# Second layer norm rebuilt: row sums from the residual addition, squares and rounding on ScalarE, spectra split by batch

## The chip, the cores and the metric

The kernel runs on one core of a Trainium2 chip. The core has five engines with queues of their own: TensorE (PE, matrix products, with weight loads as PEld), VectorE (DVE), ScalarE (ACT), GpSimd (POOL) and SyncE (SP, here only DMA issues). They meet through semaphores that are written out by hand. The metric is the device time of one execution in microseconds (us), the median of several runs.

## The reference

One transformer layer on x and a context, both 4 batches of 512 rows of 256, f32. First an autocorrelation cross-attention with 16 heads of 16, then a feed-forward block with quantised activations and ternary weights:

```python
x = x + xattn(layernorm(x), ctx, ctx, ...)
x = x + ffn(layernorm(x), ...)

def autocorr(queries, keys, values):
    q, k, v = project(queries), project(keys), project(values)
    corr = irfft(rfft(q) * conj(rfft(k)), n=L).mean(over the 16 columns of a head)
    weights, delays = top_k(corr, 6)          # per batch and head
    out = sum over the six of softmax(weights) * v shifted by its delay
    return out @ Wo.T + bo

def bitlinear(x, w, b):                        # rmsnorm, rows rounded to int8 range
    return act_quant(rmsnorm(x)) @ weight_quant(w).T + b
ffn = bitlinear(gelu(bitlinear(x, w1, b1)), w2, b2)
```

## The kernel before

A batch is four tiles of 128 rows. In the first half (to about 80 us) PE turns each batch's context and normalised x into spectra by DFT matrices, projects them there, and DVE multiplies q and k (`multiply`). Two batches at a time (g = 0, 1) DVE picks six delays (`choose`), makes the softmax weights (`weigh`), PE turns the weights g (`turn_g`) and transforms them (`spectrum_g`), and `copy_g_spectrum` (L858 to L869) leaves `g_re`, `g_im`, `g_rx`.

Around the change, for each batch n: the output spectrum is v's spectrum times that of g. DVE makes its real part (`out_re_products`, `out_re`: L883, L884, L891) and POOL its imaginary part (L1162, L1163, L1170), both into one buffer `out_f`. PE takes it back to the signal in two halves of 128 columns (`inverse`, L458, 16 passes a batch in all); ACT copies the even part out (`inverse_copy`, L641), DVE adds and subtracts the odd part (`inverse_out`, L897, L898); PE multiplies by Wo (`project`, L469); DVE adds the residual (`add_residual`, L905, two instructions of 512 elements a row).

Second norm and rounding of a batch: DVE takes `bn_stats` and `bn_aggr` (L910, L919), ACT centres with the mean (`centre`, L649), POOL makes the reciprocal root mean square from the variance (`x_rms`, L1192 to L1198), DVE takes the rows' largest magnitude (`row_max`, L924) and its reciprocal, scales and rounds to int16 (`quantise_x`, L945) and casts to bf16 (L950, the tile `xq`). POOL makes bias parts (`aug_parts`), and PE turns both (`turn_x`, L482, L484) into the banks that `down` sums in later; ACT copies them to SBUF (`copy_x`, L656, L657).

In the feed-forward half a tile goes: PE `up` (L518, L520), ACT `gelu` (L683) and `square` (L691), DVE `hidden_max` (L1035), `h_inverse`, `quantise_h` (L1046), `whole_h` (L1054), PE `turn_h` (L529), ACT `copy_h` (L698), PE `down` (L538), DVE `finish` (L1061), which adds to the residual. `finish` runs three tiles behind `hidden_max`, `down` four tiles behind `up`. PE waits for all eight `copy_x` counts ahead of its first `down`. Every engine's order is its program's order; `keep_busy` puts products of zeros on PE (L338).

Of the kernel before, what the change touches and what calls it, by code (L numbers as in the profile page):

```python
# [45 lines left out]
NPART = 6  # L46
B_SEG = 16
EPS = 1e-5
ABSENT = -3.0e38
X_LEAST = EPS * EPS  # L50
# [46 lines left out]
def build(nc, x, ctx, wq_t, wkv_t, wo_t, bq, bkv, bo, w1_t, b1, w2_t, b2, c_forward, c_signal, c_eye, c_parts, out):  # L97
    es = ExitStack()
    with es:
# [28 lines left out]
        mv2 = sb("mv2", [P, 2, NA, 2])  # L128
        mv = mv2[:, 0]
# [20 lines left out]
        chosen = sb("chosen", [GR, L])  # L150
        gsum = sb("gsum", [GR, 1])
# [8 lines left out]
        out_f = sb("out_f", [P, 2, 2, D])  # L160
# [13 lines left out]
        xinv = sb("xinv", [P, NA])  # L174
        xv = sb("xv", [P, NA])
# [72 lines left out]

        def rows(g):

            return slice(g * GR, (g + 1) * GR)

        s = {}
        for name in ("c_fwd_in", "wq_in", "wkv_in", "bias_in", "late_in", "b1_in", "b1_step", "b1_made", "s_full_made", "s_hi_made", "s_part_made", "s_mid_made", "aug_made", "aug_cleared", "w1_in", "w2_in", "x_in0", "x_in1", "x_in2", "x_in3", "c_in0", "c_in1", "c_in2", "c_in3",
# [5 lines left out]
                     "rest_made", "exp_made", "mask_made", "gsum_made", "grec_made", "g_made", "g_t_done", "g_t_copied",  # L260
                     "g_sum_made", "gs_made", "g_f_done", "g_f_copied", "g_ready",
                     "m_ab", "out_re_made", "m_cd", "out_im_made", "at_done", "pm_copied", "at_used",
                     "stats2_made", "mv2_made", "xc_made", "xmax_made", "xv_made", "xve_made", "xr_made", "xinv_made", "xdeq_made", "xround", "xq_made", "b2_added0", "b2_added1", "b2_added2", "b2_added3",
# [59 lines left out]
        def _(pe):  # L323
# [123 lines left out]
            def inverse(n, c):  # L447

                if c == 0:
                    pe.wait_ge(s["out_re_made"], n + 1)  # L450
                    pe.wait_ge(s["out_im_made"], n + 1)
# [4 lines left out]
                for ft in range(4):  # L456
                    fam, part = divmod(ft, 2)
                    mm = pe.matmul(psum[:, I_BANKS + c, fam * D:(fam + 1) * D], out_f[:, fam, part, c * P:(c + 1) * P],  # L458
# [34 lines left out]
            inverse(1, 0)  # L493
            inverse(1, 1)
            turn_g(1)
            keep_busy(X_BANKS, 4)
            spectrum_g(1)
            project(1, 0)
            project(1, 1)
            pe.wait_ge(s["consts"], 3)  # L500
            for n in (2, 3):
                inverse(n, 0)
                inverse(n, 1)
                keep_busy(M_BANKS[1], 5)
                project(n, 0)
                project(n, 1)
                turn_x(n - 2)
# [67 lines left out]
        def _(act):  # L575
# [67 lines left out]
            def centre(n):  # L643

                act.wait_ge(s["mv2_made"], n + 1)
                if n > 1:
                    act.wait_ge(s["xround"], n - 1)
                for a in range(NA):
                    ins = act.activation(xc[:, n % 2, a, :], res[:, n, a, :], ACT.Identity, bias=mv2[:, n % 2, a, 0:1], scale=-1.0)  # L649
                ins.then_inc(s["xc_made"], 1)  # L650


# [11 lines left out]
            inverse_copy(1, 0)  # L664
            inverse_copy(1, 1)
            copy_g(1)
# [8 lines left out]
            copy_x(1)  # L675
# [24 lines left out]
            for m in (0, 1):  # L700
                for j in range(NA):
# [21 lines left out]
        def _(dve):  # L723
# [47 lines left out]
            dve.memset(eps2[:], EPS * EPS)  # L771
# [3 lines left out]
            dve.memset(xc_and_least[:, :, :, D:D + 1], X_LEAST).then_inc(s["consts"], 1)  # L775
# [39 lines left out]
            def choose(g):  # L815
# [17 lines left out]
                dve.match_replace(rest[:], top[:], corr[:], -1.0e38).then_inc(s["rest_made"], 1)  # L833
# [449 lines left out]
```

## Time and profile before

| | |
|---|---|
| median of 3 runs | 181.99 us (181.75 to 182.73) |
| profiled execution | 182.84 us, span in the trace 180.8 us |
| PE / PEld busy | 159.7 us (88%) / 107.1 us (59%) |
| DVE busy | 149.8 us (83%) |
| ACT / POOL busy | 89.7 us (50%) / 83.9 us (46%) |
| chain that ended last | PE 25%, DVE 24%, issue 7%, POOL 1% of the span |

Busy is the time in which an engine ran instructions; overlapping matmul records make PE's busy time look fuller than PE's work is. The chain that ended last is followed back from the last instruction, at each step to what released it. The span is the traced part of the execution; the rest of its time lies before and after.

### The profile page before, as it was taken

How to read it: one execution, taken by the hardware profiler on the slowest of the kernel's cores; microseconds unless marked ns; L12 is line 12 of the kernel's file. 1: busy time of each engine (PE TensorE's matmuls, PEld its weight loads, DVE VectorE, ACT ScalarE, POOL GpSimd, SP SyncE). 2: the span in 40 equal slices, each digit the busy share in tenths (PEclk: the TensorE clock that was granted, in tenths of full speed). 3: DMA queues.
4: the chain of work that ended last, by engine and by line, in shares of the span. 5: the costliest groups of instructions: out<-in, count | busy, mean ns of one | idle time of the engine just before them, and what ended most of it. 6: DMA issues, size and time to landing. Idle time of an engine off the chain costs nothing.

```text
span 180.8 us, 2886 instructions
## 1 busy us (share of the span) xinstructions
PE 159.7 (88%) x869; PEld 107.1 (59%) x877; DVE 149.8 (83%) x347; ACT 89.7 (50%) x158; POOL 83.9 (46%) x150
## 2 busy tenths in 40 slices
PE   7989889998999998999994977993799999999943
PEld 2635667657655956576873755670456766555632
DVE  1537299999299996999979999779997999999992
ACT  3136615548722441211510521519449999999821
POOL 6030899754440003932009827071985654454430
PEclk9999999999999999999999999999589999999999
DMA  5999989080474000000000001616447101111012
GB/s 191 319 289 391 359 289 190 3 116 0 64 107 61 5 0 0 0 0 5 2 0 0 0 0 29 91 29 87 64 59 115 58 29 58 44 45 62 29 58 87
DMA packets 14128, 15.07 MB, mean 83 GB/s; under 512 B 1186, under 2 KB 13347, under 8 KB 14116
## 3 DMA queue, kind: packets, MB, share of 16 engines
q1 hardware_dynamic: 9892, 10.73, 17.9%
q0 software_dynamic: 4224, 4.19, 15.8%
q8 instruction: 6, 0.10, 0.2%
q14 instruction: 6, 0.05, 0.1%
HBM read 8.61 MB, written 2.10 MB: 59 GB/s over the span
## 4 chain that ended last, share of the span: by engine, by line
PE 25%; DVE 24%; issue 7%; POOL 1%; DVEq 1%; ACT 0%; POOLq 0%
PE psum L469 4%; PE psum L458 4%; DVE c_f L1046 4%; PE psum L518 4%; PE psum L538 3%; DVE res L1061 2%; DVE hmax L1035 2%; DVE stats L910 2%; PE psum L520 2%; PE psum L338 2%; PE psum L529 2%; DVE prod_sum L763 1%; DVE xmax L924 1%; DVE m_b L884 1%; DVE out_f L891 1%
## 5 line engine op out<-in xcount | busy, mean ns | idle before, releaser
L390 PE MATMUL psum<-wkv,c_f 128*128 128x512 f32 x64 | 29.0, 598 | 0.8 <-ACT c_f L580 0.8
L1035 DVE TENSOR_REDUCE hmax<-wf 128x1 f32<-128x1025 f32 x16 | 19.4, 1211 | 0.7 <-ACT wf L683 0.7
L390 PEld LDWEIGHTS psum<-wkv,c_f 128*128 128x128 f32 x64 | 11.8, 190 | 13.7 <-issue 12.4
L683 ACT ACTIVATE wf<-psum,xdeq 128x1024 f32<-128x1024 f32 x16 | 17.6, 1101 | 1.3 <-PE psum L520 1.3
L599 ACT COPY kv_f<-psum 128x512 f32<-128x512 f32 x16 | 9.1, 582 | 18.4 <-PE psum L390 18.4
L691 ACT ACTIVATE x_f<-wf 128x1024 f32<-128x1024 f32 x16 | 16.9, 1056 | 0.0
L458 PE MATMUL psum<-to_signal,out_f 128*128 128x256 f32 x64 | 14.6, 382 | 2.4 <-POOL out_f L1170 2.4
L518 PE MATMUL psum<-w1q,xq_t 128*128 128x512 bf16 x59 | 16.2, 392 | 0.5 <-issue 0.3
L538 PE MATMUL psum<-w2q,kv_f 128*128 128x256 bf16 x128 | 16.4, 273 | 0.0
L469 PE MATMUL psum<-wo,out_t 128*128 128x256 f32 x64 | 14.9, 386 | 1.3 <-DVE out_t L898 1.3
L403 PE MATMUL psum<-wq,x_f 128*128 128x256 f32 x64 | 15.1, 381 | 0.8 <-ACT x_f L580 0.8
L403 PEld LDWEIGHTS psum<-wq,x_f 128*128 128x128 f32 x64 | 12.0, 190 | 4.8 <-issue 3.5
L538 PEld LDWEIGHTS psum<-w2q,kv_f 128*128 128x128 bf16 x128 | 12.3, 98 | 4.0
L458 PEld LDWEIGHTS psum<-to_signal,out_f 128*128 128x128 f32 x64 | 12.0, 190 | 4.5 <-issue 2.8
L469 PEld LDWEIGHTS psum<-wo,out_t 128*128 128x128 f32 x64 | 11.8, 190 | 4.1 <-DVE out_t L898 2.3
L1122 POOL TENSOR_TENSOR kv_f<-kv_f,bkv_dc 1x512 f32<-1x512 f32 x4 | 5.2, 1307 | 18.9 <-ACT kv_f L599 18.9
L529 PE MATMUL psum<-eye,kv_f 128*128 128x128 bf16 x128 | 9.9, 220 | 3.5 <-DVE kv_f L1054 3.2
L698 ACT COPY kv_f<-psum 128x512 int32<-128x512 int32 x16 | 9.2, 577 | 7.2 <-PE psum L529 7.0
L1046 DVE TENSOR_SCALAR c_f<-wf,hinv 128x1024 int16<-128x1024 f32 x16 | 12.0, 753 | 0.6
L338 PE MATMUL psum<-zeros 128*128 128x512 bf16 x32 | 11.1, 498 | 1.5 <-DVE zeros L767 1.2
L1162 POOL TENSOR_TENSOR m_c<-kv_f,g_rx 128x512 f32<-128x512 f32 x4 | 5.1, 1286 | 14.5 <-DVE g_im L869 14.4
L529 PEld LDWEIGHTS psum<-eye,kv_f 128*128 128x128 bf16 x128 | 7.6, 98 | 6.9 <-DVE kv_f L1054 5.8
(164 smaller groups left out, 351.0 us busy)
## 6 DMA issues: line engine op xcount, KB each, us to landing
ctx_in<-in_ctx SPq DMA_DIRECT2D x4, 512.0 KB, 5.1
res<-in_x SPq DMA_DIRECT2D x4, 512.0 KB, 6.5
res<-bo_all POOLq DMA_DIRECT2D x4, 512.0 KB, 5.2
res<-b_all POOLq DMA_DIRECT2D x4, 512.0 KB, 5.9
out<-res SPq DMA_DIRECT2D x16, 128.0 KB, 1.7
wf<-in_w_t SPq DMA_DIRECT2D x1, 1024.0 KB, 8.3
wf<-in_w_t SPq DMA_DIRECT2D x2, 512.0 KB, 9.7
wkv<-in_wkv_t SPq DMA_DIRECT2D x1, 512.0 KB, 7.5
```

The source lines that it names most:

```text
L338: pe.matmul(bank(b), zeros[:, 0:P], zeros[:], start=True, stop=True)
L390: mm = pe.matmul(bank(K_BANKS + ft), c_f[:, c, ft * P:(ft + 1) * P], wkv[:, c, :], start=(c == 0), stop=(c == NC - 1))
L403: mm = pe.matmul(psum[:, Q_BANKS + fam, part * D:(part + 1) * D], x_f[:, c, ft * P:(ft + 1) * P], wq[:, c, :], start=(c == 0), stop=(c == ...
L458: mm = pe.matmul(psum[:, I_BANKS + c, fam * D:(fam + 1) * D], out_f[:, fam, part, c * P:(c + 1) * P], to_signal[:, ft, :], start=(ft == 0) ...
L469: mm = pe.matmul(psum[:, O_BANKS + half, k * D:(k + 1) * D], out_t[:, c, SLOT[a], :], wo[:, c, :], start=(c == 0), stop=(c == NC - 1))
L518: pe.matmul(dst, xq_t[:, m, j, c, :], w1q[:, c, cols], start=(c == 0), stop=False)
L529: mm = pe.transpose(t_bank(j % 2)[:, k * P:(k + 1) * P], hq[:, j % 2, k * P:(k + 1) * P], eye16[:])
L538: mm = pe.matmul(psum[:, Y_BANKS + j % 2, 0:D], hq_t[:, j % 2, k, :], w2q[:, k, :], start=(k == 0), stop=(k == NK - 1))
L683: act.activation(hid[j], hb, ACT.Gelu, scale=xdeq[:, m, j:j + 1]).then_inc(s["hid_made"], 1)
L691: act.activation(hsquare, hid[j], ACT.Square, scale=FF ** -0.5, accum_out=hss[:, j:j + 1]).then_inc(s["hss_made"], 1)
L1035: dve.tensor_reduce(hmax[:, j:j + 1], hid_and_least[j], AX.X, ALU.max, apply_absolute_value=True).then_inc(s["hmax_made"], 1)
L1046: dve.tensor_scalar(hround[:, j % 2, :], hid[j], hinv[:, j:j + 1], 127.0, ALU.mult, ALU.mult).then_inc(s["hround"], 1)
```

## The change

The output spectrum of a batch is no longer split by real and imaginary part but by batch: POOL makes all six instructions for batches 0, 1 and 3 (`out_spectrum`), DVE those of batch 2 in two halves of columns (`out_spectrum_halves`, twelve instructions of 256 elements a row), and `out_f` has two buffers. `weigh` makes mask, product and sum in one instruction, and the division by the sum goes into the matrix with which PE turns g (`g_diag`); `turn_g(1)` stands between the halves of `inverse(1)`. The residual addition gives row sums (four instructions of 256 elements). ACT centres with them (256 times the centred value, negated), squares with a sum, and rounds (`round_x`). In PE's order, `up(0,0)` stands ahead of `project(3)`, and the turns of batches 0, 1 and 3 move; ACT's and DVE's orders follow.

```diff
@@ PE
-                    mm = pe.transpose(psum[:, G_BANKS[g], a * GR:(a + 1) * GR], chosen[:, a * P:(a + 1) * P], eye[0:GR, 0:GR])
+                    mm = pe.matmul(psum[:, G_BANKS[g], a * GR:(a + 1) * GR], chosen[:, a * P:(a + 1) * P], g_diag[:],
+                                   start=True, stop=True)
@@ inverse
-                if c == 0:
-                    pe.wait_ge(s["out_re_made"], n + 1)
-                    pe.wait_ge(s["out_im_made"], n + 1)
+                if n == FIRST_LATE:
+                    pe.wait_ge(s["out_half_made"], 2 * c + 2)
+                elif c == 0:
+                    pe.wait_ge(s["out_re_made"], by_pool(n))
+                    pe.wait_ge(s["out_im_made"], by_pool(n))
@@ order
             inverse(1, 0)
+            turn_g(1)
             inverse(1, 1)
-            turn_g(1)
-            keep_busy(X_BANKS, 4)
             spectrum_g(1)
             project(1, 0)
             project(1, 1)
+            inverse(2, 0)
+            inverse(2, 1)
+            keep_busy(X_BANKS, 5)
+            project(2, 0)
+            project(2, 1)
             pe.wait_ge(s["consts"], 3)
-            for n in (2, 3):
-                inverse(n, 0)
-                inverse(n, 1)
-                keep_busy(M_BANKS[1], 5)
-                project(n, 0)
-                project(n, 1)
-                turn_x(n - 2)
...
+            inverse(3, 0)
+            inverse(3, 1)
+            turn_x(0)
+            up(0, 0)
+            project(3, 0)
+            project(3, 1)
+            turn_x(1)
...
-                    up(m, j)
+                    if t:
+                        up(m, j)
                     if t == 1:
                         turn_x(2)
                     if t == 2:
                         keep_busy(T_BANKS + 1, 9)
                         turn_h(0, TURNED)
+                    if t == 3:
                         turn_x(3)
@@ ACT
+            def square_x(n):
+                act.wait_ge(s["xc_made"], n + 1)
+                if n > 1:
+                    act.wait_ge(s["xv_made"], n - 1)
+                for a in range(NA):
+                    ins = act.activation(xn[:, a, :], xc[:, n % 2, a, :], ACT.Square, scale=D ** -0.5, accum_out=xss[:, n % 2, a:a + 1])
+                ins.then_inc(s["xss_made"], 1)
+
+            def round_x(n):
+                act.wait_ge(s["xscale_made"], n + 1)
+                if n:
+                    act.wait_ge(s["xq_made"], n)
+                for a in range(NA):
+                    ins = act.activation(xround[:, a, :], xc[:, n % 2, a, :], ACT.Identity, scale=xscale[:, a:a + 1])
+                ins.then_inc(s["xround"], 1)
...
             centre(0)
+            square_x(0)
             inverse_copy(2, 0)
             inverse_copy(2, 1)
             centre(1)
-            copy_x(0)
+            round_x(0)
+            square_x(1)
             inverse_copy(3, 0)
             inverse_copy(3, 1)
             centre(2)
-            copy_x(1)
+            copy_x(0)
+            round_x(1)
+            square_x(2)
...
                     if t == 0:
+                        copy_x(1)
+                        round_x(2)
+                        square(0, 0)
                         centre(3)
                     if t == 1:
+                        square_x(3)
                         copy_x(2)
-                    square(m, j)
-                    if t == 2:
+                        square(0, 1)
+                        round_x(3)
+                    if t > 1:
+                        square(m, j)
+                    if t == 3:
                         copy_x(3)
@@ DVE
-                dve.tensor_tensor(rest[:, 0:L], corr[:, 0:L], rest[:, 0:L], ALU.not_equal).then_inc(s["mask_made"], 1)
-                dve.tensor_tensor_reduce(out=expd[:], in0=expd[:], in1=rest[:, 0:L], scale=1.0, scalar=0.0,
-                                         op0=ALU.mult, op1=ALU.add, accum_out=gsum[:]).then_inc(s["gsum_made"], 1)
+                dve.scalar_tensor_tensor(chosen[:], rest[:, 0:L], TAKEN, expd[:], ALU.is_le, ALU.mult,
+                                         accum_out=gsum[:]).then_inc(s["gsum_made"], 1)
...
-                dve.tensor_scalar(chosen[:], expd[:], grec[:, 0:1], None, ALU.mult).then_inc(s["g_made"], 1)
+                dve.tensor_scalar(g_diag[:], eye[0:GR, 0:GR], grec[:, 0:1], None, ALU.mult).then_inc(s["g_made"], 1)
...
+            def out_spectrum_halves(n):
...
+                for c in range(NC):
+                    h = slice(c * H // NC, (c + 1) * H // NC)
+                    cols = slice(c * P, (c + 1) * P)
+                    dve.tensor_tensor(m[0][:, :, h], v[0][:, :, h], g_r[:, :, h], ALU.mult)
+                    dve.tensor_tensor(m[1][:, :, h], v[1][:, :, h], g_i[:, :, h], ALU.mult).then_inc(s["m_half_made"], 1)
+                    dve.tensor_tensor(m[2][:, :, h], v[1][:, :, h], g_x[:, :, h], ALU.mult)
+                    dve.tensor_tensor(m[3][:, :, h], v[0][:, :, h], g_i[:, :, h], ALU.mult).then_inc(s["m_half_made"], 1)
+                    dve.wait_ge(s["m_half_made"], 2 * c + 1)
+                    dve.tensor_tensor(out_f[:, n % 2, :, 0, cols], m_halves[:, 0, :, cols], m_halves[:, 1, :, cols],
+                                      ALU.subtract).then_inc(s["out_half_made"], 1)
...
-                x1 = res[:, n, 2 * half:2 * half + 2, :].rearrange("p a d -> p (a d)")
-                dve.tensor_tensor(x1, x1, bank(O_BANKS + half), ALU.add).then_inc(s["at_used"], 1)
+                for k in range(2):
+                    a = 2 * half + k
+                    ins = dve.tensor_tensor_reduce(out=res[:, n, a, :], in0=res[:, n, a, :], in1=psum[:, O_BANKS + half, k * D:(k + 1) * D],
+                                                   scale=1.0, scalar=0.0, op0=ALU.add, op1=ALU.add, accum_out=row_sum[:, n % 2, a:a + 1])
+                ins.then_inc(s["at_used"], 1)
...
+            dve.wait_ge(s["late_in"], LATE)
             weigh(0)
-            dve.wait_ge(s["late_in"], LATE)
...
-            out_re_products(2)
-            out_re(2)
-            stats2(0)
-            mean_var2(0)
-            for n in (2, 3):
...
+            out_spectrum_halves(FIRST_LATE)
+            add_residual(1, 0)
+            add_residual(1, 1)
+            inverse_out(2, 0)
+            row_max(0)
+            inverse_out(2, 1)
+            x_scales(0)
+            x_deq(0)
+            row_max(1)
+            x_scales(1)
+            whole_x(0)
+            add_residual(2, 0)
+            add_residual(2, 1)
+            inverse_out(3, 0)
+            inverse_out(3, 1)
+            x_deq(1)
             row_max(2)
-            x_inverse(2)
-            quantise_x(2)
-            x_deq(2)
+            x_scales(2)
+            whole_x(1)
...
+                    t = NA * m + j
                     hidden_max(m, j)
+                    if t == 0:
+                        add_residual(3, 0)
+                        add_residual(3, 1)
+                        x_deq(2)
...
-                    if (m, j) == (0, 0):
+                    if t == 0:
+                        whole_x(2)
+                    if t == 1:
                         row_max(3)
-                        x_inverse(3)
-                        quantise_x(3)
+                        x_scales(3)
                         x_deq(3)
+                    if t == 2:
+                        whole_x(3)
@@ POOL
+            out_spectrum(0)
+            pool.wait_ge(s["cross_made"], 4 * NG)
+            out_spectrum(1)
             x_rms(0)
-            out_im_products(3)
-            out_im(3)
+            pool.wait_ge(s["out_half_made"], 2 * NC)
+            out_spectrum(3)
             aug_parts(0)
             add_b2(0)
             x_rms(1)
...
+            h_deq(0, 0)
             x_rms(3)
-            h_deq(0, 0)
+            h_deq(0, 1)
             aug_parts(3)
             add_b2(3)
```

`x_scales` is `row_max`'s reciprocal and a multiplication by -127 (four elements a row); `whole_x` is the cast to bf16 (L950) alone.

## Rows read from the trace of the kernel before

**Rows 1.** DVE in order of time: start us, us, engine, line, operation.

```profile
123.67 0.18 DVE L928 RECIPROCAL xinv<-xmax 128x4 f32<-128x4 f32 x1
...
131.87 1.19 DVE L1035 TENSOR_REDUCE hmax<-wf 128x1 f32<-128x1025 f32 x1
...
134.52 1.20 DVE L1035 TENSOR_REDUCE hmax<-wf 128x1 f32<-128x1025 f32 x1
...
139.29 0.48 DVE L1061 SCALAR_TENSOR_TENSOR res<-psum,hdeq,res 128x256 f32<-128x256 f32 x1 [0.22 <-PE psum L538]
...
141.01 1.21 DVE L1035 TENSOR_REDUCE hmax<-wf 128x1 f32<-128x1025 f32 x1
...
143.85 1.22 DVE L1035 TENSOR_REDUCE hmax<-wf 128x1 f32<-128x1025 f32 x1
```

**Rows 2.** The chain that ended last, 87 to 108 us: start us, us, what.

```profile
87.33 3.45 PE psum L458 x16
90.78 0.36 PE psum L425 x4
...
91.30 0.81 PE psum L338 x3
...
94.42 0.09 DVE g_im L869
...
98.16 1.33 DVE stats L910 x4
...
99.88 1.18 DVE res L905 x2
...
102.91 1.11 DVE xmax L924
...
105.07 0.33 DVE out_t L898
...
107.33 1.06 DVE xround L945 x4
```

**Rows 3.** POOL in order of time.

```profile
71.87 1.47 POOL L1162 TENSOR_TENSOR m_c<-kv_f,g_rx 128x512 f32<-128x512 f32 x1 [2.77 <-DVE g_im L869]
...
76.56 1.06 POOL L1162 TENSOR_TENSOR m_c<-kv_f,g_rx 128x512 f32<-128x512 f32 x1
...
81.65 1.28 POOL L1170 TENSOR_TENSOR out_f<-m_c,m_d 128x512 f32<-128x512 f32 x1 [3.01 <-PE psum L458]
...
100.53 1.03 POOL L1198 TENSOR_TENSOR xr<-xve,half_neg 128x4 f32<-128x4 f32 x1
```

**Rows 4.** PE in order of time; brackets: idle before, released by.

```profile
77.54 3.62 PE L458 MATMUL psum<-to_signal,out_f 128*128 128x256 f32 x16
81.77 1.91 PE L416 MATMUL psum<-to_signal,cross 128*32 128x256 f32 x8 [0.61 <-DVE cross L813]
...
99.56 3.69 PE L458 MATMUL psum<-to_signal,out_f 128*128 128x256 f32 x16 [2.42 <-POOL out_f L1170]
...
127.17 1.03 PE L482 MATMUL psum<-eye,xq 128*128 128x128 bf16 x8 [3.76 <-POOL aug L1210]
```

**Rows 5.** ACT in order of time, first tiles of the second half.

```profile
123.16 1.69 ACT L649 ACTIVATE xc_and_least<-res,mv 128x256 f32<-128x256 f32 x4
124.76 1.04 ACT L691 ACTIVATE x_f<-wf 128x1024 f32<-128x1024 f32 x1
...
125.80 1.09 ACT L683 ACTIVATE wf<-psum,xdeq 128x1024 f32<-128x1024 f32 x1
...
129.02 0.57 ACT L657 COPY xq_t<-psum 128x512 int32<-128x512 int32 x1
```

**Rows 6.** The page's forty slices of the span, granted TensorE clock.

```profile
PEclk9999999999999999999999999999589999999999
```

**Rows 7.** PE in half-microsecond stretches: us, busy (instructions), granted clock, DMA.

```profile
125.50:126.00 0.50, 0.00 (x0) 0.73 0.00 0
...
132.50:133.00 0.50, 0.50 (x4) 0.94 0.01 0
```

More of the change, by code:

```diff
@@ L46 @@
 NPART = 6
+FIRST_LATE = NB // NG
 B_SEG = 16
@@ L457, in inverse @@
                     fam, part = divmod(ft, 2)
-                    mm = pe.matmul(psum[:, I_BANKS + c, fam * D:(fam + 1) * D], out_f[:, fam, part, c * P:(c + 1) * P],
+                    mm = pe.matmul(psum[:, I_BANKS + c, fam * D:(fam + 1) * D], out_f[:, n % 2, fam, part, c * P:(c + 1) * P],
                                    to_signal[:, ft, :], start=(ft == 0), stop=(ft == 3))
@@ L886, in out_re @@
-            def out_re(n):
-                dve.wait_ge(s["m_ab"], n + 1)
-                if n:
-                    dve.wait_ge(s["at_done"], n * 4 - 2)
-                dve.tensor_tensor(out_f[:, :, 0, :], m_a[:], m_b[:], ALU.subtract).then_inc(s["out_re_made"], 1)
+            def out_spectrum_halves(n):
+                dve.wait_ge(s["g_ready"], n // (NB // NG) * 3 + 3)
+                dve.wait_ge(s["at_done"], n * 4 - 6)
+                v = [by_heads(kv_f[:, n, part:part + 3:2, D:2 * D]) for part in range(2)]
+                g_r, g_i, g_x = [g[:, :, bass.ds(n * H, H)].unsqueeze(3).broadcast_to([P, 2, H, DK]) for g in (g_re, g_im, g_rx)]
+                m = [by_heads(m_halves[:, k]) for k in range(4)]
+                for c in range(NC):
[8 more added lines that the diff above has]
+                                      ALU.subtract).then_inc(s["out_half_made"], 1)
+                    dve.wait_ge(s["m_half_made"], 2 * c + 2)
+                    dve.tensor_tensor(out_f[:, n % 2, :, 1, cols], m_halves[:, 2, :, cols], m_halves[:, 3, :, cols],
+                                      ALU.add).then_inc(s["out_half_made"], 1)
@@ L903, in add_residual @@
                     dve.wait_ge(s[f"res_made{n}"], 16)
-                x1 = res[:, n, 2 * half:2 * half + 2, :].rearrange("p a d -> p (a d)")
-                dve.tensor_tensor(x1, x1, bank(O_BANKS + half), ALU.add).then_inc(s["at_used"], 1)
-            def stats2(n):
-                dve.wait_ge(s["at_used"], n * 4 + 4)
-                for a in range(NA):
-                    ins = dve.bn_stats(stats[:, a, :], res[:, n, a, :])
-                ins.then_inc(s["stats2_made"], 1)
-            def mean_var2(n):
-                dve.wait_ge(s["stats2_made"], n + 1)
-                if n > 1:
-                    dve.wait_ge(s["xv_made"], n - 1)
-                    dve.wait_ge(s["xc_made"], n - 1)
-                for a in range(NA):
-                    ins = dve.bn_aggr(mv2[:, n % 2, a, :], stats[:, a, :])
-                ins.then_inc(s["mv2_made"], 1)
+                    if n > 1:
+                        dve.wait_ge(s["xc_made"], n - 1)
+                for k in range(2):
[3 more added lines that the diff above has]
+                ins.then_inc(s["at_used"], 1)
             def row_max(n):
@@ L937, in x_deq, with whole_x @@
                 dve.reciprocal(s_full[:], xdeq[:, n]).then_inc(s["s_full_made"], 1)
-            def quantise_x(n):
-                dve.wait_ge(s["xinv_made"], n + 1)
-                if n:
-                    dve.wait_ge(s["xq_made"], n)
-                for a in range(NA):
-                    ins = dve.tensor_scalar(xround[:, a, :], xc[:, n % 2, a, :], xinv[:, a:a + 1], -127.0, ALU.mult, ALU.mult)
-                ins.then_inc(s["xround"], 1)
+            def whole_x(n):
                 dve.wait_ge(s["xround"], n + 1)
@@ L1234, in _ @@
             add_b2(2)
+            h_deq(0, 0)
             x_rms(3)
-            h_deq(0, 0)
+            h_deq(0, 1)
             aug_parts(3)
             add_b2(3)
-            for m in (0, 1):
-                for j in range(NA):
-                    if (m, j) != (0, 0):
-                        h_deq(m, j)
+            for t in range(2, 2 * NA):
+                h_deq(t // NA, t % NA)
             with pool.Fori(2, NB) as m:
```

103 lines of the change are left out of this document (40 added, 63 removed).

## The prediction

> **What bounds the kernel now.** I read the slices of the page first (PE and DVE both busy nearly everywhere, PE's granted clock full everywhere but in two slices from 127 us on [rows 6]), then the chain of waits, then each engine in order of time. From the fifth tile of the second half on, DVE sets the pace: `hidden_max` starts at 141.01 and again at 143.85, 2.84 us apart with no idle time between [rows 1], twelve tiles long. So what the change is worth is when that fifth `hidden_max` starts. The instruction that decides it is `finish` of the first tile at 139.29, which has just waited 0.22 us for PE's first `down` [rows 1]; 1.72 us later the fifth tile begins. Further up the chain runs through PE and DVE in turn [rows 2], with one clear hole: PE idles 2.42 us before `inverse(2)` at 99.56 because the sum on POOL is late [rows 4].
>
> **The change part by part.** I carry one clock through the new order, in microseconds of this trace.
>
> *g and the first spectra.* DVE loses two of batches 0 and 1's products, sums and the mask. What it gains there is not the end: POOL now makes all six instructions of a batch's spectrum. It started at 71.87 [rows 3]; four products at 1.06 and two sums at 1.28, uncontended [rows 3], end at 78.7, so `inverse(0)` starts 1.1 later than its 77.54 [rows 4]. Back come the 0.61 that `correlate(1)` waited for DVE [rows 4] and the filler before `spectrum_g(1)`, 0.81 or more [rows 2]. The turn of g becomes a true f32 product, two passes for each of the four transposes that took 0.36 [rows 2]: between 0 and 0.8 more, I take 0.4, twice the row. The copy of g and its folding stand behind `inverse(1,1)`, half of a 3.45 block [rows 2]. Net about 0: g is ready at 94.5 as now [rows 2], give or take 0.8. `weigh(1)` may stand behind one POOL sum (up to 1.28), but PE only needs it 0.8 later than it would then be done; its cover is `inverse(1,0)`. The moved wait for the late constants costs nothing: `correlate(0)`, which `choose(0)` follows, waits for the same four transfers.
>
> *Batch 2's spectrum in halves on DVE.* Twelve instructions of 256 elements at 0.33 [rows 2]: 4.0. End 98.5; before, the POOL sum released `inverse(2)` at 99.56 [rows 4]. `project(1)`, moved ahead of nothing, covers the first half and most of the second, so PE's 2.42 hole closes.
>
> Here POOL's `x_rms(0)` runs beside DVE. POOL's product at 71.87 met DVE's products of the same batch and took 1.47, where the same shape took 1.06 at 76.56 [rows 3]; so two-input instructions of the two engines hold each other up. The long operation of `x_rms` takes 1.03 [rows 3], so its price here lies between 0 and 1.0; it works on four elements of a row, so I take 0.1. The Trainium skill, "SBUF — State Buffer", section "Who interferes with whom", says the port pair that GpSimd shares with VectorE is an exclusive lock, held for the whole instruction. The stretched product agrees with that (0.41 over); for a four-element instruction no row here shows it, and by that rule the sum below would be 1.0 higher.
>
> *Residual and norm.* Per batch DVE loses 1.33 of `bn_stats` [rows 2] and the aggregation. Each 512-element addition (0.59 [rows 2]) becomes two of 256 with a sum: the trace has no such row; it is at least 0.33 and hardly more than 0.59 each; I take 0.42, nearest the 256-element row plus a read. ACT gets four squares and four roundings of 256 elements per batch. Four centrings take 1.60 from start to next start [rows 5]; I price the roundings alike (bounds 1.06, what DVE needed for four [rows 2], and 2.3, four times the 0.57 of a 512-wide copy [rows 5]), the squares at 1.85 within 1.6 and 2.3.
>
> *Down to the last projection.* After 98.5 DVE does four additions (1.7), `inverse_out(2,0)` (0.66), `row_max(0)` (1.11) and `inverse_out(2,1)` (0.66 and its end 0.1) [rows 2]: 102.7. PE: `project(2)` and `inverse(3)`, 16 f32 passes each, 3.55 (between the 3.45 and 3.69 of [rows 2, 4]): 109.9. POOL's spectrum 3 (six instructions from 98.5, ready 105.3) is covered by `project(2)`. ACT: last inverse copy 0.4, `centre(2)` 1.6, then `copy_x(0)`, 0.85 with its 0.57 second part [rows 5]: 112.8. `up(0,0)` waits for it and now stands ahead of `project(3)`: six 512-wide passes, 1.35 by the filler's 0.2 to 0.27 each [rows 2]; `project(3)` 3.55; `turn_x(1)` twelve 128-wide passes, 0.8 (eight took 1.03 at half clock [rows 4]): 118.6.
>
> *The first tiles, where ACT now does the norm.* ACT from 118.6: `copy_x(1)` 0.75, `round_x(2)` 1.6, a square 1.04, `centre(3)` 1.6, `gelu(0,1)` 1.1 [rows 5]: 124.8. The squares of batch 2 are before that, under PE's `project(3)`; without this cover they would cost up to 1.85. DVE: tile 1, 2.65 (131.87 to 134.52 [rows 1]), `row_max(3)` and two tiny steps of about 0.2 (0.18 [rows 1]): 129.0. ACT: `round_x(3)` 1.6 and `gelu(0,2)` 1.1: 131.8. DVE: tile 2, 2.65, and `whole_x(3)` 0.4: 134.85, where it was done ahead of 131.87 before. On POOL's queue, `aug_parts(3)` now stands behind `h_deq(0,1)` and its square; it ends near 131 and is covered by that. The `add_b2` transfers go out behind it as before and are first needed by `finish`, each some 10 us later at least.
>
> Now the new wait. `turn_x(3)` needs that; behind it on PE's queue stand `turn_h` of the second tile, `up(1,0)` and the first `down`. `copy_h(1)` on ACT waits for `turn_h`, and behind it stand a square and `copy_x(3)`, whose end the first `down` awaits, because both use the same banks. And `finish` of the first tile on DVE awaits `down`, with the fourth tile's quantisation and the fifth `hidden_max` queued behind it. PE has had nothing to do since about 128.6. In the trace PE idled 3.76 us before `turn_x(2)` at 127.17 [rows 4], and its granted clock was 0.73 at 125.5 and came back only at 132.5 (0.94) [rows 7], half (1.2 of 2.4 GHz) between. A 6 us hole should do the same: `turn_x(3)` 1.55 and `turn_h` 1.03, then ACT 0.5 + 1.04 + 0.85, `down` 1.04 (eight passes twice as wide as those that took 1.03 at half clock), 0.3 for handoffs: `finish` at 141.15. Plus 1.72: the fifth `hidden_max` at 142.9 instead of 141.01.
>
> **Sum.** +1.9 us. The profiled execution took 182.84 with a span of 180.8; the median shown is 181.99, so I put the sum on the median: 183.9.
>
> **The rivals.** A change within 0.5% (0.9 us) cannot be told from none here.
>
> A. *The clock stays full* over PE's hole. Then `turn_x(3)` and `turn_h` take 0.8 and 0.5, the sum is +0.6, 182.6. For it: the 2.42 us hole at 99.56 is as long as what preceded the fall, and the slices show no fall there [rows 6]. Against it: this hole is more than twice as long.
>
> B. *The batch-3 turn stops being what `finish` waits for*; the other side. Place: the first `down`. If `xq` of batch 3 is written by 133.0 with a half clock, or by 134.3 with a full one, the result is a tie; every microsecond earlier is a microsecond won, down to DVE going straight on from its fourth tile, -3.0 (179.0). For it: 40 us of terms lead to my 134.85, and roundings at DVE's price would take 1.0 off. Against it: no term is above a row by more than some tenths. With 2 us off and full clock, 180.5.
>
> C. *An earlier fall of the clock.* PE also idles 2.1 us before `up(0,0)` (110.8 to 112.8). If the clock falls there, `up(0,0)` and some of `project(3)` run at half: +1.35 and about +1.2, 186.4. Against it: the 2.42 hole, after which the clock was full [rows 4, 6].
>
> D. *DVE is held by POOL or pays more for sums.* If POOL's 1.03 operation holds DVE's products for its whole length [rows 3], +1.0; additions at 0.59 each add 0.7: 185.0 to 185.6.
>
> **How the numbers follow.** Likeliest case 0.45 (own range 182.9 to 184.9), A 0.20, B 0.15, C 0.08, D 0.12. Faster 0.15 from B; same 0.20 from A, whose upper end touches slower as the likeliest's lower end touches same; slower 0.65. The range reaches into half of B and leaves out most of C: 180.8 to 185.6.
>
> **What would show it.** PE starting `inverse(2)` near 97 and DVE's fifth `hidden_max` near 142.9 with an idle time of 4 us or more on DVE before the first `finish`, released by PE's `down`; PE idle 5 to 6 us before `turn_x(3)` and half clock in it; the first gelu near 116 on ACT, and what it leads by lost again by tile 4. I am wrong if DVE passes from tile 3 to tile 4 without that wait, if ACT's small instructions cost much less than 0.4, or if the stretch to g differs by more than 0.8.

## The result, and the profile after

The changed kernel took 184.14 us (median of 4 runs, 184.04 to 185.48) where the kernel before took 182.36 (4 runs, 181.75 to 184.29): a ratio of 1.0120, 95% interval 1.0082 to 1.0159. The ratios in this document count the fast executions of both kernels alone, so they are not the quotients of the medians. The change made the kernel slower by about 2 us (1.8 by the medians, 2.2 by the ratio). In the profiled execution it took 184.06 us, with a span of 181.9.

The page of the changed kernel (busy time of each engine; the granted TensorE clock in forty slices of the span):

```profile
PE 157.6 (87%) x869; PEld 107.3 (59%) x876; DVE 131.5 (72%) x325; ACT 103.0 (57%) x206; POOL 87.5 (48%) x156
...
PEclk9999999999999999999999999999858999999999
```

VectorE lost 18 us of work (131.5 against 149.8) and the span grew. The clock has one dip as before [rows 6], but about 5 us later by the count below, and over `turn_x(3)` instead of `turn_x(2)`. Where the time went is read from starts, and these need one correction: the profiled executions did not start alike. The first `MAX8` on DVE, ahead of everything that the change touches, is in the kernel before and in the changed one at:

```profile
57.89 0.68 DVE L827 MAX8 top<-corr 32x8 f32<-32x512 f32 x1
```

```profile
57.12 0.68 DVE L874 MAX8 top<-corr 32x8 f32<-32x512 f32 x1
```

So I count from that row. The fifth `hidden_max`, from which DVE goes on without idle time, is at 141.01 - 57.89 = 83.12 before [rows 1] and at 142.05 - 57.12 = 84.93 after: +1.81. The span shows 1.1 of it, as 0.77 went the other way ahead of the change. The kernels below are compared in the same way: their medians carry differences that arise elsewhere. Such a count is of one execution per kernel, the profiled one.

PE in order of time, changed kernel (in brackets idle time before it and who ended it), for [rows 4]:

```profile
77.82 3.69 PE L471 MATMUL psum<-to_signal,out_f 128*128 128x256 f32 x16 [0.82 <-issue]
...
96.81 3.73 PE L471 MATMUL psum<-to_signal,out_f 128*128 128x256 f32 x16
...
102.36 3.72 PE L482 MATMUL psum<-wo,out_t 128*128 128x256 f32 x16 [0.75 <-DVE out_t L941]
...
112.32 1.04 PE L528 MATMUL psum<-w1q,xq_t 128*128 128x512 bf16 x3 [2.03 <-ACT xq_t L692]
...
134.25 1.01 PE L495 MATMUL psum<-eye,xq 128*128 128x128 bf16 x8 [6.69 <-issue]
...
135.71 1.04 PE L539 MATMUL psum<-eye,kv_f 128*128 128x128 bf16 x8
...
139.19 1.05 PE L548 MATMUL psum<-w2q,kv_f 128*128 128x256 bf16 x8 [0.62 <-ACT xq_t L692]
```

The 2.42 us hole before `inverse(2)` is gone, and the loss is at 134.25: `turn_x(3)` starts after 6.69 us of nothing on PE, and takes 1.01 instead of 0.61 (its shape at full clock), as does `turn_h` behind it (1.04). The granted clock of three stretches beside it, for [rows 7] (length, PE busy with its instructions, then weight loads, DVE, ACT, POOL, the clock, DMA):

```profile
130.50:131.00 0.50, 0.00 (x0) 0.00 (x0) 0.00 (x0) 0.50 (x1) 0.50 (x1) 0.86 0.00 0
132.50:133.00 0.50, 0.00 (x0) 0.00 (x0) 0.47 (x2) 0.50 (x3) 0.28 (x1) 0.50 1.19 174
137.50:138.00 0.50, 0.50 (x3) 0.16 (x3) 0.00 (x0) 0.50 (x1) 0.00 (x0) 0.81 0.00 0
```

ACT in order of time, for [rows 5]:

```profile
123.03 1.09 ACT L723 ACTIVATE wf<-psum,xdeq 128x1024 f32<-128x1024 f32 x1
...
128.41 1.70 ACT L685 ACTIVATE xround<-xc_and_least,xscale 128x256 int16<-128x256 f32 x4 [0.91 <-DVE xscale L965]
130.02 1.09 ACT L723 ACTIVATE wf<-psum,xdeq 128x1024 f32<-128x1024 f32 x1
...
136.78 0.59 ACT L738 COPY kv_f<-psum 128x512 int32<-128x512 int32 x1 [3.15 <-PE psum L539]
...
138.57 0.57 ACT L692 COPY xq_t<-psum 128x512 int32<-128x512 int32 x1
```

DVE in order of time, for [rows 1]:

```profile
98.07 0.42 DVE L933 TENSOR_TENSOR out_f<-ctx_in 128x256 f32<-128x256 f32 x1
98.40 0.41 DVE L951 CUSTOM_DVE_ANT_0 res<-res,psum 128x256 f32<-128x256 f32 x1
...
99.77 0.41 DVE L940 TENSOR_TENSOR out_t<-pm,psum 128x256 f32<-128x256 f32 x1
...
124.15 1.22 DVE L1053 TENSOR_REDUCE hmax<-wf 128x1 f32<-128x1025 f32 x1 [3.02 <-ACT wf L723]
...
128.21 0.17 DVE L965 TENSOR_SCALAR xscale<-xinv 128x4 f32<-128x4 f32 x1
...
131.14 1.22 DVE L1053 TENSOR_REDUCE hmax<-wf 128x1 f32<-128x1025 f32 x1 [2.36 <-ACT wf L723]
...
133.73 0.42 DVE L980 CAST xq<-xround 128x1024 bf16<-128x1024 int16 x1
134.06 1.21 DVE L1053 TENSOR_REDUCE hmax<-wf 128x1 f32<-128x1025 f32 x1
...
140.33 0.48 DVE L1079 SCALAR_TENSOR_TENSOR res<-psum,hdeq,res 128x256 f32<-128x256 f32 x1 [5.05 <-issue]
...
142.05 1.21 DVE L1053 TENSOR_REDUCE hmax<-wf 128x1 f32<-128x1025 f32 x1
...
144.89 1.21 DVE L1053 TENSOR_REDUCE hmax<-wf 128x1 f32<-128x1025 f32 x1
```

The reader sees the chain in these rows: scales of batch 3 on DVE (128.21), its rounding on ACT (128.41) and `gelu` behind it (130.02), the third `hidden_max` that had to wait for that gelu (131.14, 2.36 idle) and the cast queued behind it (133.73), `turn_x(3)` (134.25), `turn_h`, `copy_h` (136.78, 3.15 idle), `copy_x(3)` (its long part 138.57), `down` (139.19, released by it), and `finish` at 140.33 after 5.05 us in which DVE did nothing. The row of `finish` names no releaser ("issue"). That it waits for `down` is read from the starts: it stands 1.13 to 1.14 us behind that of `down` here and in e1 to e4 and e6 to e8, wherever those put `down`, and 1.55 behind in e10, where `down` took 1.46 instead of 1.05. The next `hidden_max` comes 2.84 us later, as before.

### The profile page after: what moved, and what is told of

It is laid out like the page before. It is cut to its first block, busy times and chain, and to the rows that moved or that the text cites. A ratio compares the mean times of both kernels' runs of the same rounds, so it can differ in the third digit from the quotient of the medians.

```text
span 181.9 us, 2918 instructions
## 1 busy us (share of the span) xinstructions
PE 157.6 (87%) x869; PEld 107.3 (59%) x876; DVE 131.5 (72%) x325; ACT 103.0 (57%) x206; POOL 87.5 (48%) x156
## 4 chain that ended last, share of the span: by engine, by line
PE 58%; DVE 15%; issue 10%; ACT 10%; POOL 2%; DMA 2%; DVEq 1%; ACTq 0%; POOLq 0%
PE psum L400 16%; PE psum L413 7%; PE psum L471 6%; PE psum L482 6%; DVE c_f L1064 4%; PE psum L342 3%; PE psum L343 3%; PE psum L548 3%; DVE res L1079 2%; DVE hmax L1053 2%; ACT kv_f L612 2%; PE psum L338 2%; PE psum L426 2%; DMA ctx_in<-in_ctx 2%; PE psum L528 2%
## 5 line engine op out<-in xcount | busy, mean ns | idle before, releaser
L1148 POOL TENSOR_TENSOR kv_f<-kv_f,bkv_dc 1x512 f32<-1x512 f32 x4 | 5.7, 1415 | 19.0 <-ACT kv_f L618 19.0
L1205 POOL TENSOR_TENSOR hms<-hss,eps 128x1 f32<-128x1 f32 x16 | 5.9, 368 | 15.2 <-ACT x_f L731 15.2
L1079 DVE SCALAR_TENSOR_TENSOR res<-psum,hdeq,res 128x256 f32<-128x256 f32 (+1 forms) x16 | 7.6, 477 | 6.6 <-issue 5.1
L660 ACT COPY pm<-psum 128x256 f32<-128x256 f32 x8 | 3.0, 372 | 16.2 <-PE psum L471 16.2
```

The source lines that it names most:

```text
L1079: dve.scalar_tensor_tensor(res[:, m, j, :], psum[:, Y_BANKS + j % 2, 0:D], hdeq[:, j:j + 1], res[:, m, j, :], ALU.mult, ALU.add).then_inc( ...
```

## The experiments

Each kernel was timed against the kernel before on the same chip, not all on the same one; "offset" is the start of the fifth `hidden_max` in the profiled execution, counted from the first `MAX8`. That `MAX8` stands at 56.70 to 57.12 in all but the kernel before (57.89) and e1 (58.16).

| kernel | median, us (runs) | ratio, 95% | offset | expected |
|---|---|---|---|---|
| before | 182.36 (4) | | 83.12 | |
| changed | 184.14 (4) | 1.0120 (1.0082 to 1.0159) | 84.93 | 85.0 (142.9 - 57.89) |
| e1_filler | 184.61 (6) | 1.0137 (1.0075 to 1.0199) | 83.92 | 83.7 |
| e4_copy_first | 183.84 (12) | 1.0125 (1.0075 to 1.0174) | 84.32 | 84.2 |
| e2_dve_round3 | 181.64 (12) | 0.9944 (0.9902 to 0.9986) | 82.31 | 79.3 to 79.9 |
| e3_order3 | 180.40 (6) | 0.9891 (0.9810 to 0.9972) | 80.64 | 80.5 |
| e6_chain_out | 179.69 (6) | 0.9835 (0.9798 to 0.9872) | 79.12 | 79.2 |
| e7_round2 | 178.13 (6) | 0.9717 (0.9660 to 0.9774) | 77.55 | 77.7 |
| e5_front_only | 184.19 (7) | 1.0092 (1.0059 to 1.0125) | 83.85 | 81.9 |
| e9_front_filler | 181.20 (12) | 0.9937 (0.9904 to 0.9971) | 82.17 | 82.2 |
| e8_norm_only | 187.89 (6) | 1.0264 (1.0210 to 1.0318) | 89.57 | 86.2 |
| e10_norm_filler | 185.38 (6) | 1.0171 (1.0119 to 1.0223) | 86.65 | 86.2 |

The theory: batch 3's rounding reaches `xq` late, and `turn_x(3)`, at half clock, with all that is queued behind it to `finish`, is the loss. The rivals: the clock alone; the plain amount of work that ACT took over; for the front (the spectra and g), that it gains nothing.

**e1_filler: the clock by itself.**

```diff
                     if t == 3:
+                        keep_busy(T_BANKS + 1, 28)
                         turn_x(3)
```

> 28 products of zeros on PE fill the hole between up(0,3) and turn_x(3); nothing else changes. Theory (the order: batch 3's turn, second tile's turn, copies and first down in a row, and DVE's finish behind them; half clock is a part of it): PE keeps its full clock, turn_x(3) takes 0.8 instead of 1.5 us and turn_h 0.45 instead of 1.0, so the fifth hidden_max comes 1.2 us earlier than in the changed kernel and the time is 1.2 lower; DVE still idles near 4 us ahead of the first finish. Rival clock-alone: the whole loss of 1.8 us goes. Rival ACT-work (ACT's 13 us of added work makes it slower wherever it stands): no change.

PE, `turn_x(3)`, and DVE, `finish`, in e1_filler:

```profile
135.30 0.61 PE L495 MATMUL psum<-eye,xq 128*128 128x128 bf16 x8 [0.64 <-issue]
```

```profile
140.36 0.48 DVE L1080 SCALAR_TENSOR_TENSOR res<-psum,hdeq,res 128x256 f32<-128x256 f32 x1 [4.03 <-issue]
```

`turn_x(3)` took 0.61, and the offset fell by 1.01. Of `finish`'s 5.05 us of idle time 4.03 stayed: the clock is some 1.0 us of the wait, not the wait. The time does not show this gain (ratio 1.0137 against 1.0120): the profiled execution lost it ahead of the change, with its first `MAX8` at 58.16, 1.04 later than in the changed kernel; what the other five did there is not on record. So the 1.0 us rests on one trace.

**e4_copy_first: one piece of the queue.** ACT's `copy_x(3)` ahead of `copy_h(1)` and a square:

```diff
                     gelu(m, j)
+                    if t == 3:
+                        copy_x(3)
                     if t >= COPIED:
                         copy_h(m, j)
...
-                    if t == 3:
-                        copy_x(3)
```

> On ACT the copy of batch 3's turn stands ahead of copy_h of the second tile and the square instead of behind them. Theory: PE's first down no longer waits for the square and starts behind up(1,0), at 138.4 instead of 139.2: 0.7 us lower time. Rivals: clock-alone and ACT-work both no change.

The offset fell by 0.61; the ratio, 1.0125, is too coarse to show that. So ACT's queue between `turn_h` and `down` is a part of the path, in about the size of what was taken out of it.

**e2_dve_round3 and e3_order3: the rounding, and the order alone.** e2 gives batch 3's four roundings back to DVE (behind `x_scales(3)`, the cast at once behind them, `x_deq(3)` after both); e3 leaves every instruction on its engine and only moves three on DVE:

```diff
+                    if t == 1:
+                        row_max(3)
+                        x_scales(3)
+                    if t == 2:
+                        whole_x(3)
                     hidden_max(m, j)
...
                     if t == 1:
-                        row_max(3)
-                        x_scales(3)
                         x_deq(3)
-                    if t == 2:
-                        whole_x(3)
```

> Batch 3 alone is rounded by DVE again, straight after its row_max and scales, with the cast behind it; ACT loses round_x(3). Theory: xq of batch 3 is written near 129.8 instead of 134.15, turn_x(3) starts near 130 with a full clock, the first down is done near 134.6, DVE's wait ahead of the first finish falls from 5.05 to under 1 us, and the fifth hidden_max comes 5 to 5.6 us earlier than in the changed kernel: about 178.6, faster than both kernels. Rival ACT-work: only the 1.6 us of one rounding are won. Rival clock-alone: 1.8 us.

> ACT keeps all roundings; only DVE's order changes: row_max and scales of batch 3 stand ahead of tile 1's hidden_max, its cast ahead of tile 2's. Theory: ACT's round_x(3) starts about 1 us earlier (127.4), the cast stands no longer behind tile 2, aug_parts(3) is then what turn_x(3) waits for (about 130.5), and the fifth hidden_max comes about 4.4 us earlier than in the changed kernel: about 179.7. Rival ACT-work: no change. Rival clock-alone: 1.2 to 1.8 us.

PE, `turn_x(3)` in e2_dve_round3 and in e3_order3:

```profile
131.47 0.93 PE L495 MATMUL psum<-eye,xq 128*128 128x128 bf16 x8 [4.13 <-POOL aug L1244]
```

```profile
130.29 0.62 PE L495 MATMUL psum<-eye,xq 128*128 128x128 bf16 x8 [2.96 <-POOL aug L1239]
```

e3 did what was expected (4.29 off) with ACT's whole load in place: it is not the amount of work on ACT, it is where batch 3 stands in DVE's queue. In the changed kernel `row_max(3)` stood behind the second tile's `hidden_max` and quantisation, and the cast behind the third's. e2 gained 2.62 where 5 to 5.6 had been expected. The cast was early (129.36), but `x_deq(3)` now stood behind the roundings, POOL's bias parts waited for it, and they released `turn_x(3)` (the releaser in the row) at 131.47, after a hole of 4.13 us, and at half clock again (0.93). `finish` still waited 3.50 us there.

**e6_chain_out and e7_round2: the rest of the chain.** e6 is e3 with `aug_parts(3)` ahead of `h_deq(0,1)` on POOL and e4's `copy_x(3)`; e7 is e6 with batch 2's roundings on DVE, in its idle time before the first `hidden_max`:

```diff
@@ e6, on e3
+            aug_parts(3)
             h_deq(0, 1)
-            aug_parts(3)
@@ e7, on e6
             whole_x(1)
+            quantise_x(2)
...
                         copy_x(1)
-                        round_x(2)
```

> The order of e3_order3 (row maximum and scales of batch 3 ahead of the second hidden_max, its cast ahead of the third) with two more moves along the same chain: aug_parts(3) ahead of h_deq(0,1) on POOL, and copy_x(3) straight behind the fourth gelu on ACT. My theory, that the turn of batch 3, its copy and the first down set finish: in e3_order3 turn_x(3) waited 2.96 us and was released by POOL's aug at 130.29; with aug first it starts 0.8 earlier, its copy follows the fourth gelu at 132.3 and not a copy and a square later at 133.8, and down starts at 133.2 and not 134.66. So finish is 1.5 us earlier and the fifth hidden_max is at 79.2 from the first MAX8 (80.64 in e3_order3, 84.93 in the changed kernel); ratio to the kernel before near 0.981. Rival, in which DVE's own work or ACT's gelus already set the pace in e3_order3 and finish's remaining idle 2.10 us is given back behind it: 80.3 to 80.6, ratio as e3_order3.

> e6_chain_out, and batch 2's four roundings go from ACT to DVE, behind DVE's cast of batch 1, where DVE idled 1.99 us before the first hidden_max in e3_order3. My theory: on ACT those four stand between copy_x(1) and the second gelu (118.55 to 120.16), and everything to finish hangs on that gelu, so it starts 1.6 us earlier, and the fifth hidden_max is at 77.7 from the first MAX8, 1.5 under e6_chain_out; ratio near 0.973. DVE's 1.06 us fit into its idle time. Rival 1, ACT's load is not on the path (PE's second up, which ended 120.2 in e3_order3, or POOL's chain for batch 3 is): under 0.5 us gained, 78.8 to 79.2. Rival 2, the roundings on DVE push the first hidden_max past its gelu: a loss of up to 1.0.

DVE's fifth `hidden_max` in e3_order3, and in e6_chain_out:

```profile
137.52 1.21 DVE L1053 TENSOR_REDUCE hmax<-wf 128x1 f32<-128x1025 f32 x1
```

```profile
135.98 1.21 DVE L1053 TENSOR_REDUCE hmax<-wf 128x1 f32<-128x1025 f32 x1
```

DVE's `finish` and the fifth `hidden_max` in e7_round2:

```profile
132.62 0.48 DVE L1086 SCALAR_TENSOR_TENSOR res<-psum,hdeq,res 128x256 f32<-128x256 f32 x1 [0.55 <-issue]
...
134.34 1.22 DVE L1060 TENSOR_REDUCE hmax<-wf 128x1 f32<-128x1025 f32 x1
```

Both gains arrived in full in the profiled executions, 1.52 and 1.57; by the ratios they are 1.0 and 2.2 us. `finish` now waits 0.55 us. e6 keeps every instruction on its engine; e7 keeps the change but for batch 2's four roundings, and beats both kernels: ratio 0.9717 to the kernel before, 4.6 us by the medians.

**e5_front_only and e9_front_filler: the first half of the change alone.** e5 is the kernel before with the new spectra, `weigh` and turn of g, and the old norm in its old order:

```diff
-            out_re_products(2)
-            out_re(2)
+            out_spectrum_halves(FIRST_LATE)
             stats2(0)
             mean_var2(0)
```

> The kernel before with only the first half of the change: the spectra split by batch over POOL and DVE, batch 2 in halves on DVE, g turned between the two halves of inverse(1). The norm, its roundings and its order stay as before. My theory: the front part is worth something by itself, and the norm's rows on ACT and their order around the first tiles cost more than that. In the changed kernel the 2.42 us hole before inverse(2) is gone, but spectrum 3 is made on POOL and project(1) is already used up as cover, so not all of it reaches the end: counted from the first MAX8 of DVE, the fifth hidden_max at 81.9 (83.12 in the kernel before, 84.93 in the changed one), 1.2 us under the kernel before, a ratio near 0.993. Rival 1, the front gains nothing that reaches the end (the hole moves to the next stage): 83.1, ratio 1.00. Rival 2, the front itself is part of the loss: above 83.5, ratio above 1.002. Rival 3, the whole 2.4 us hole passes on: 80.7, ratio 0.987.

PE, `inverse(2)` and `project(2)`; DVE, the first statistics and the first half of `inverse_out(2)`; and a stretch of PE's clock, all of e5_front_only:

```profile
96.51 3.73 PE L469 MATMUL psum<-to_signal,out_f 128*128 128x256 f32 x16
...
105.49 5.41 PE L480 MATMUL psum<-wo,out_t 128*128 128x256 f32 x16 [4.17 <-DVE out_t L904]
```

```profile
98.10 1.40 DVE L916 BATCH_NORM_STATS2 stats<-res 128x6 f32<-128x256 f32 x4
...
103.96 0.41 DVE L903 TENSOR_TENSOR out_t<-pm,psum 128x256 f32<-128x256 f32 x1
```

```profile
107.00:107.50 0.50, 0.50 (x3) 0.41 (x2) 0.25 (x2) 0.00 (x0) 0.13 (x1) 0.50 0.00 0
```

My expectation failed: the offset rose by 0.73. `inverse(2)` is 2.0 us earlier (39.69 after the first `MAX8`, 41.67 before), and nothing follows from it, since `inverse_out(2)` on DVE still stands behind the statistics, a residual, statistics again and a row maximum, 98.10 to 103.96, as long as in the kernel before. DVE even begins them 1.1 us later by the count (41.28 after the first `MAX8`, 40.19 before), since it now makes batch 2's whole spectrum ahead of them, and `project(2)` starts 1.1 later too (48.67, 47.56 before). The hole moved to `project(2)`, got longer (4.17) and so took the clock with it: `project(2)` 5.41 us where 3.72 is its time. e9 fills that hole:

```diff
-                keep_busy(M_BANKS[1], 5)
+                keep_busy(M_BANKS[1], 23 if n == 2 else 5)
                 project(n, 0)
```

> e5_front_only with 18 more idle products on PE behind inverse(2), over its hole of 4.17 us before project(2). In e5_front_only project(2) took 5.41 us and not 3.72, with half a clock in it, and the fifth hidden_max came at 83.85 from the first MAX8 (83.12 in the kernel before). My theory: of that loss 1.7 is the clock behind the hole, and project(2), inverse(3) and project(3) hand it on: with the hole filled project(2) takes 3.72, the fifth hidden_max is at 82.2, ratio to the kernel before near 0.995. Rival, DVE's queue sets everything behind project(2) and the clock costs nothing: 83.8, ratio as e5_front_only.

82.17 was measured. So the front alone is worth 0.95, and its clock fall took 1.68 back. In most executions that fall seems to cost more: the profiled one of e5 was the fastest of seven, and by the ratios e5 and e9 are 2.8 us apart.

**e8_norm_only and e10_norm_filler: the other half alone.** The changed kernel with the old spectra, mask and turn of g:

```diff
-            out_spectrum_halves(FIRST_LATE)
+            out_re_products(2)
+            out_re(2)
             add_residual(1, 0)
...
             x_scales(0)
+            out_re_products(3)
+            out_re(3)
             x_deq(0)
```

> The other half of the change by itself: the changed kernel with the spectra, the mask and the turn of g as they were in the kernel before (real parts on DVE, imaginary parts on POOL, one buffer), and with the new norm, its roundings on ACT and its order. My theory after e5_front_only: the two halves need each other. There the front alone was lost at once, because DVE's old norm (98.10 to 103.96) stood ahead of inverse_out(2,0). With the new norm the front is worth something: without it inverse(2) is 2 us late again, project(2) starts at 46.6 from the first MAX8 and not at 45.2, and all behind it shifts by as much: fifth hidden_max at 86.2 (84.93 in the changed kernel), ratio 1.018. Rival 1, the front is worth nothing here either: 84.9, ratio 1.012. Rival 2, the front is a loss here too, by the 0.7 of e5_front_only: 84.2, ratio 1.008.

PE in e8_norm_only, `inverse(2)` and `up(0,0)`, and a stretch of the clock in each:

```profile
98.21 5.38 PE L462 MATMUL psum<-to_signal,out_f 128*128 128x256 f32 x16 [2.24 <-issue]
...
114.86 1.44 PE L520 MATMUL psum<-w1q,xq_t 128*128 128x512 bf16 x3 [2.02 <-ACT xq_t L684]
```

```profile
98.50:99.00 0.50, 0.50 (x2) 0.41 (x2) 0.00 (x0) 0.00 (x0) 0.42 (x2) 0.50 0.00 0
...
115.50:116.00 0.50, 0.50 (x2) 0.15 (x1) 0.05 (x1) 0.50 (x3) 0.50 (x1) 0.50 0.00 0
```

The sign was right, the size far too small: 4.64 more than the changed kernel, where 1.3 was expected. `inverse(2)` has its hole back and the clock fell at its end (5.38); it fell again at `up(0,0)`. e10 puts products into these two holes:

```diff
+                if n == 2 and c == 0:
+                    pe.wait_ge(s["at_used"], 5)
+                    keep_busy(I_BANKS, 9)
                 if c == 0:
                     pe.wait_ge(s["out_re_made"], n + 1)
...
             turn_x(0)
+            keep_busy(M_BANKS[1], 8)
             up(0, 0)
```

> e8_norm_only with idle products on PE in two of its holes: 9 ahead of inverse(2), 8 ahead of up(0,0). In e8_norm_only the granted clock fell behind both: inverse(2) took 5.38 us and not 3.7, up(0,0) 2.1 and not 1.3, project(3) 4.52 and not 3.62, 3.35 us in all, and the fifth hidden_max came at 89.57 from the first MAX8, where 86.2 had been expected. My theory: the surplus is the clock, and nothing else is lost without the front part beyond those 86.2. With the holes filled the fifth hidden_max is at 86.2, ratio to the kernel before near 1.018. Rival, in which the late project(2) has a second cause (DVE's 3.96 us wait ahead of inverse_out(2,0), or the spectra on POOL and DVE against each other): above 88, ratio above 1.022. Filler that starts late or lasts too long may add some tenths.

86.65, against 86.2: 2.92 of the 3.35 were the clock. Of the 0.45 left over 0.4 arises behind `turn_x(3)`: that starts 1.31 later than in the changed kernel, `finish` 1.72 later, as `down` took 1.46 instead of 1.05. The profiled execution of e8 is one of the three with the lowest mean clock of its six; by the ratios the norm alone loses 4.8 us and not the 6.45 of the offsets.

## Why the prediction was right

The named case came, with its place and its size. The steps, both columns counted from the first `MAX8` (the prediction's times less 57.89, the trace's less 57.12):

| step | predicted | measured |
|---|---|---|
| `inverse(0)` starts | 20.8 | 20.70 |
| DVE's halves end | 40.6 | 41.28 |
| `inverse(2)` starts | near 39.1 | 39.69 |
| `project(2)` starts | 44.8 | 45.24 |
| `up(0,0)` starts | 54.9 | 55.20 |
| scales of batch 3 ready, next on DVE | 71.1 | 71.16 |
| cast of batch 3 ends | 77.0 | 76.94 |
| `finish` starts | 83.3 | 83.21 |
| fifth `hidden_max` | 85.0 | 84.93 |

The errors on the way run from -0.1 to +0.7 and cancel; that the end is met to 0.1 is partly luck, the order of waits is not.

**g and the first spectra.** POOL's six instructions were priced rightly. The halves ended 0.7 late, within the 0.8 allowed. The turn of g is 0.3 of it: it took 1.07 us in its eight passes, 0.7 more than the four of [rows 2], where I had taken 0.4 more. Nearly 0.3 is a step that the prediction put at nothing: `inverse(1)` starts 3.82 behind `project(0)` (83.29 to 87.11) where it was 3.56 before, just after POOL's second spectrum ends (85.75 and 1.26 in the rows at the end).

**Residual and norm.** I took 0.42 for an addition with a sum; four of them start 0.34 apart (98.40 to 99.77). Four squares took 1.60 where I had 1.85, four roundings 1.61 where I had 1.60. The smaller prices gave back part of the late g.

**Rivals.** A (full clock) and B (the turn no longer awaited) did not come: clock 0.50 at 132.5, `finish` idle 5.05. C did not come in this kernel (2.03 us before `up(0,0)`, and 1.04 for its products), but it did in e8_norm_only at that very place, behind a hole of the same length. So my reason against C, the length of the hole, was not sound, and that C stayed away is in part luck. D: POOL's operation beside the halves cost nothing (rows at the end), and neither did the sums.

**What the prediction did not see.** It costed both halves of the change only together. e5 and e8 show that neither is good alone as it stands: by the offsets the front +0.73, the norm +6.45, both +1.81 (with the holes filled, -0.95 and +3.53 in e9 and e10). The new norm clears DVE's queue ahead of `inverse_out(2)`, which is what lets the front's gain through, and the front closes the hole in which the clock falls under the new norm. And the loss itself was an order, not a price: with a few steps of batch 3 moved and every instruction on its engine (e6) the offset is 5.8 us better, some 1.0 of it the clock, which no longer falls there (e1).

## What to carry to other kernels

Taking 18 us off the engine that sets the pace was worth nothing here by itself: follow the last batch through every queue to the first instruction of the steady state, and place its steps ahead of the tile work, on all engines. A hole in PE that is closed upstream shows up downstream unless whatever is queued on the next engine is moved as well; try the halves of a change separately. Where a plan leaves PE idle for 2 us or more, price the products behind the hole at half clock too: here the clock fell behind holes of 2.02 us and longer, and stayed full behind others of up to 2.96.

## What the runs showed of the hardware

**The length of a hole does not tell by itself whether the clock falls.** It stayed full over 2.42 us before `inverse(2)` [rows 4], 2.03 before `up(0,0)` in the changed kernel and 2.96 in e3_order3; in e8_norm_only it fell behind 2.24 and behind 2.02, at those same two places. What PE did before these holes differs between the kernels; which part of that decides was not tried. The mean clock differs between executions of one kernel as well, and the time with it: e7_round2 took 176.22 and 176.26 us in the two with a mean clock of 1.00, and 178.04 to 179.28 in the four with 0.99. The kernel before, timed beside the experiments, has medians of 181.04, 182.25 and 183.26 us at 0.99, 0.98 and 0.97 (7, 25 and 29 executions). Against that the changed kernel's 184.04 to 184.23 at 0.98 is still a loss of 1.8; compare executions of like clock before a difference of 1% is believed.

**POOL holds DVE up beside some instructions, not beside all.** `weigh` took 0.68 us alone and 1.53 beside a POOL sum of 512 elements, and an `x_deq` of four elements a row took 1.31 beside another, where it else takes 0.22. But POOL's reciprocal root (1.09 us, four elements) stood beside DVE's halves and these kept their 0.34 us from start to start. The Trainium skill, "SBUF — State Buffer", section "Who interferes with whom", says that the engine that comes first has the shared ports for the whole instruction and the other stands; it says so of VectorE's two-port modes, and of two inputs from SBUF, as here, only that they contend with a GpSimd instruction that reads SBUF. `weigh` agrees with that: POOL's sum began 0.27 us ahead of it. `x_deq` was held for as long, though its row begins 0.02 ahead of POOL's, so who came first cannot be read there. The root beside the halves does not agree, if the whole instruction is meant, and there the measurement decides: the halves would have ended some 1.0 later. Nor does length decide: POOL's products of 512 elements from 98.56 on left DVE's additions, with one input in PSUM, at 0.34 (98.40 to 99.77 above). DVE, then POOL, changed kernel:

```profile
58.88 0.68 DVE L886 SCALAR_TENSOR_TENSOR chosen<-rest,expd 32x512 f32<-32x512 f32 x1
...
86.02 1.53 DVE L886 SCALAR_TENSOR_TENSOR chosen<-rest,expd 32x512 f32<-32x512 f32 x1
...
97.06 0.42 DVE L927 TENSOR_TENSOR ctx_in<-kv_f,g_rx 128x256 f32<-128x256 f32 x1
97.40 0.42 DVE L928 TENSOR_TENSOR ctx_in<-kv_f,g_im 128x256 f32<-128x256 f32 x1
...
102.61 1.31 DVE L970 SCALAR_TENSOR_TENSOR xdeq<-xmax,wdeq,xr 128x4 f32<-128x4 f32 x1
```

```profile
85.75 1.26 POOL L1198 TENSOR_TENSOR out_f<-m_c,m_d 128x512 f32<-128x512 f32 x1
...
96.61 1.09 POOL L1226 TENSOR_TENSOR xr<-xve,half_neg 128x4 f32<-128x4 f32 x1
...
98.56 1.06 POOL L1189 TENSOR_TENSOR m_a<-kv_f,g_re 128x512 f32<-128x512 f32 x1 [0.86 <-DVE out_f L933]
...
102.63 1.27 POOL L1196 TENSOR_TENSOR out_f<-m_a,m_b 128x512 f32<-128x512 f32 x1
```

**Sums cost nearly nothing.** Reading the accumulator is a row of its own on both engines (0.08 us on DVE, 0.18 to 0.19 on ACT), but squares of 256 elements with a sum start 0.40 us apart on ACT, as do centrings without one, and additions with a sum 0.34 apart on DVE, where additions of that size without one take 0.33 from the chain [rows 2]. ACT, changed kernel:

```profile
94.46 0.40 ACT L677 ACTIVATE xn<-xc_and_least 128x256 f32<-128x256 f32 x1
94.77 0.19 ACT L677 ACTIVATION_READ_ACCUMULATOR xn<-xc_and_least 128x1 f32 x1
94.86 0.40 ACT L677 ACTIVATE xn<-xc_and_least 128x256 f32<-128x256 f32 x1
```
